# A kernel of eight blocks, changed in its output projections, causal convolution, mixture stages, delta memory and the loads of its heads

**Profiler page.** The page is one execution under the profiler, slowest core; times in us unless marked ns, Lnnn a source line. Parts: engine busy times, 40 slices in busy tenths (PEclk is TensorE's granted clock), DMA queues, the critical chain, the costliest instruction groups (busy, mean ns, idle before and its releaser), DMA issues. The chain is left out here.

```text
span 6683.5 us, 116265 instructions
## 1 busy us (share of the span) xinstructions
PE 5189.7 (78%) x33128; PEld 2961.2 (44%) x33129; DVE 4409.3 (66%) x10077; ACT 3569.9 (53%) x6862; POOL 1684.0 (25%) x5172
## 2 busy tenths in 40 slices
PE   7996678977998779979564666667666665799978
PEld 4684565843443434436332333333333333344456
DVE  5434795346776678841585888888888885788631
ACT  2132222212656246633236999999999993266622
POOL 0303002030000000000004676666676671000000
PEclk9898897988999889989786877777777777899989
DMA  2231002335443454520021111111111112635320
GB/s 91 92 112 51 0 0 73 118 99 129 74 73 62 146 95 79 82 73 1 12 94 59 34 34 36 32 35 35 32 35 35 32 29 69 164 62 84 52 64 26
DMA packets 322231, 418.59 MB, mean 63 GB/s; under 512 B 61665, under 2 KB 208994, under 8 KB 321570
## 3 DMA queue, kind: packets, MB, share of 16 engines
q1 hardware_dynamic: 309282, 377.45, 23.9%
q0 software_dynamic: 12288, 33.57, 1.6%
HBM read 257.57 MB, written 152.04 MB: 61 GB/s over the span
## 5 line engine op out<-in xcount | busy, mean ns | idle before, releaser
L2505 ACT ACTIVATE attn_b_heads_signs<-attn_b_heads_scores,attn_b_heads_at_now 128x256 bf16<-128x256 f32 (+6 forms) x1792 | 1465.1, 819 | 67.5 <-POOLq L2646 29.6
L2017 ACT ACTIVATE ffn_heads_pt<-ffn_heads_sct 128x1024 f32<-128x1024 f32 (+3 forms) x768 | 588.7, 811 | 347.8 <-PE ffn_heads_sct L1948 266.7
L2397 PE MATMUL attn_b_heads_sc<-attn_b_heads_ka,attn_b_heads_qa 96*128 96x512 bf16 (+3 forms) x768 | 319.5, 499 | 472.1 <-DVE attn_b_heads_scores L2684 366.8
L2070 DVE TENSOR_REDUCE ffn_heads_nmax<-ffn_heads_sc 128x1 f32<-128x512 f32 (+1 forms) x896 | 582.7, 687 | 117.8 <-PE ffn_heads_sc L1922 67.5
L1919 PE MATMUL ffn_heads_sc<-ffn_heads_ks,ffn_heads_qs 96*128 96x512 bf16 (+3 forms) x1536 | 484.7, 344 | 71.8 <-DMA ffn_heads_v<-v_rows 62.9
L2739 DVE MAX8 attn_b_heads_below<-attn_b_heads_sc 128x8 f32<-128x256 f32 (+6 forms) x448 | 371.4, 834 | 120.2 <-issue 85.9
L2684 DVE TENSOR_SCALAR_CACHE_REDUCE attn_b_heads_scores<-attn_b_heads_sc 128x128 f32<-128x128 f32 (+7 forms) x512 | 373.4, 757 | 89.9 <-PE attn_b_heads_sc L2400 75.9
L1944 PE MATMUL ffn_heads_sct<-ffn_heads_qs,ffn_heads_ks 99*128 99x512 bf16 (+3 forms) x1536 | 408.7, 328 | 6.2 <-DMA ffn_heads_qs<-ffn_heads_mrow 3.5
L2017 ACT ACTIVATE attn_a_heads_pt<-attn_a_heads_sct 128x1024 f32<-128x1024 f32 (+3 forms) x384 | 295.8, 811 | 189.6 <-PE attn_a_heads_sct L1948 147.1
L2716 DVE TENSOR_SCALAR_CACHE_REDUCE attn_b_heads_above<-attn_b_heads_scores,attn_b_heads_below 128x256 bf16<-128x256 f32 (+6 forms) x448 | 363.1, 872 | 41.3 <-POOL attn_b_heads_below L2623 41.3
L2523 ACT ACTIVATE attn_b_heads_pt<-attn_b_heads_sct 128x512 f32<-128x512 f32 x576 | 335.6, 593 | 82.8 <-PE attn_b_heads_sct L2451 81.3
(11 more groups left out here) (441 smaller groups left out, 12166.1 us busy)
## 6 DMA issues: line engine op xcount, KB each, us to landing
qk<-ffn_qkv_part SPq DMA_DIRECT2D x96, 256.0 KB, 2.5
ffn_heads_qs<-qk SPq DMA_DIRECT2D x192, 128.0 KB, 4.5
ffn_heads_ks<-qk SPq DMA_DIRECT2D x192, 128.0 KB, 7.1
ffn_xs<-rows_sorted SPq DMA_DIRECT2D x36, 512.0 KB, 4.2
products_sorted<-ffn_y SPq DMA_DIRECT2D x36, 512.0 KB, 3.2
v_rows<-ffn_qkv_vt SPq DMA_DIRECT2D x8, 2048.0 KB, 8.3
ffn_heads_v<-v_rows SPq DMA_DIRECT2D x32, 512.0 KB, 8.8
qk<-attn_a_qkv_part SPq DMA_DIRECT2D x48, 256.0 KB
```

What stands on the lines that cost most here:

```text
L2017: nc.scalar.activation(pt[:, j % PT, 2 * p:2 * p + 2, 0:nb * P], sct[:, p, :, 0:nb * P], ACT.Exp).then_inc(pt_full, 1)
L2070: last = nc.vector.tensor_reduce(flat[:, first:second + 1:step], sc[:, bank, 0:len(fill) * w].rearrange("p (n k) -> p n k", k=w), AX.X, AL ...
L2397: last = nc.tensor.matmul(sc[:, n % 2, lo:hi], q[:, t * P:(t + 1) * P], k[:, lo:hi], start=True, stop=not has and not more)
L2505: last = nc.scalar.activation(signs[:, OFF[t] - P:OFF[t + 1] - P], scores[:, h % 4, OFF[t]:OFF[t + 1]], ACT.Sign, bias=at_now[:, h % 4, 0, ...
```

**Timings so far.**

- median of 3 runs: 6692.36 us
- the profiled execution's own time: 6685.28 us
- its span: 6683.5 us
- mean granted TensorE clock: 0.86
- TensorE busy: 5189.7 us (78%)
- VectorE busy: 4409.3 us (66%)
- ScalarE busy: 3569.9 us (53%)
- GpSimd busy: 1684.0 us (25%)

**Reference program.**

```python
x = x + holographic(_layernorm(x), w_qkv, w_out)
x = x + shared_and_routed(_layernorm(x), ...)        # mixture, first time
x = x + delta_memory(_layernorm(x), W_k, W_v, W_q)
x = x + shared_and_routed(_layernorm(x), ...)        # mixture, second time
x = x + dense_attention(_layernorm(x), w_qkv, b_qkv, w_out, b_out)
x = x + l1_ffn(_layernorm(x), ...)                   # causal attention, then an MLP
x = x + topk_attention(_layernorm(x), ...)           # convolution, rotation, top-k
x = x + l1_ffn(_layernorm(x), ...)

# mixture, xf = rows of 256
shared = silu(xf @ sw1) * (xf @ sw3) @ sw2
s = sigmoid(xf @ router_w.T); topk_idx = top_k(s + router_bias, 2)
routed = sum over the two chosen experts of gate * (gelu(xf @ ew1[e]) @ ew2[e])
# delta memory, per step
k_norm = k_t / (norm(k_t, axis=-1) + 1e-06)          # 32 blocks of 8
delta = v_t - einsum('bnij,bnj->bni', S, k_norm)
S = tanh(S + einsum('bni,bnj->bnij', delta, k_norm))
Sq = einsum('bnij,bnj->bni', S, q_t); out = Sq * silu(Sq)
# every attention: 16 heads of 16; at its end
out = softmax(...) @ v                               # sums of the exponentials divide here
return out @ w_out (+ bias)
# before the projections of the top-k attention, on q, k and v
out = kernel[0] * padded[:, 0:s]
for i in range(1, 4): out = out + kernel[i] * padded[:, i:i + s]
```

**Modification.** In each output projection the inverted sums no longer pass through DRAM: they stay on 64 partitions, and TensorE multiplies them with a matrix of ones and zeros, so that PSUM holds each head's inverse on its 16 partitions; y has 4 PSUM banks instead of 8. The convolution and the transposition become one TensorE product of the rows with a band matrix that holds the taps, with a second small product for the three rows that reach over a tile's edge. In the mixture the first shared block's up products are issued between the router's transposes, the ranks are turned into places after that block's down products, the down products have 2 PSUM banks instead of 4, and 32 gathered tiles fit instead of 16. In delta memory keys are normalised group by group beside the projections, and the last passes take four tiles at a time. In the heads of dense and causal attention the values have their own semaphores, the first values' load follows the second quad's q and k, and the third quad's loads follow the first quad's rows of maxima. The diff, cut to its core:

```diff
...
-    HSR, GR = 6, 16
+    HSR, GR = 6, 32
...
-        NU = 2 * SC
+        NU, BESIDE = 2 * SC, 3
         first, second = list(range(EARLY)), list(range(EARLY, NB))
 
-        def in_turn(ks, up_half, down):
-            up_half(ks[0], 0)
-            up_half(ks[0], 1)
+        def in_turn(ks, up_half, down, started=False):
+            if not started:
+                up_half(ks[0], 0)
+                up_half(ks[0], 1)
...
+            def up_one(k, u):
+                n = k * NU + u
+                w, m = (w1s, w3s)[u % 2], u // 2
+                if n >= 4:
+                    pe.wait_ge(up_free[n % 4], n // 4)
+                for c in range(DC):
+                    last = nc.tensor.matmul(up[:, n % 4, :], w[:, c, m * P:(m + 1) * P], xt[:, c, k * BLK:(k + 1) * BLK],
+                                            start=(c == 0), stop=(c == DC - 1))
+                last.then_inc(up_full, 1)
+
             for i in range(NT // 2):
                 if i >= 2:
                     pe.wait_ge(xt_full, i - 1)
@@ -540,6 +551,10 @@
                 last.then_inc(tr_full, 1)
                 if i == 1:
                     pe.wait_ge(router_in, 16 * len(loads))
+                if i == BESIDE:
+                    pe.wait_ge(shared_in, 16 * len(shared))
+                if 0 <= i - BESIDE < NU:
+                    up_one(0, i - BESIDE)
...
-                    if n >= 4:
-                        pe.wait_ge(dn_used, n - 3)
+                    if n >= 2:
+                        pe.wait_ge(dn_used, n - 1)
                     for m in range(SC):
-                        last = nc.tensor.matmul(dn[:, n % 4, 0:D], hs[:, (k * SC + m) % HSR, t * P:(t + 1) * P], w2s[:, m, :],
+                        last = nc.tensor.matmul(dn[:, n % 2, 0:D], hs[:, (k * SC + m) % HSR, t * P:(t + 1) * P], w2s[:, m, :],
...
-            def up_first(k, half):
-                up_half(k, half)
-                if (k, half) == (first[0], 1):
+            def down_first(k):
+                down(k)
+                if k == first[0]:
                     count_before()
 
-            def down_first(k):
-                if k == first[0]:
-                    pe.wait_ge(before_read, 1)
-                down(k)
-
-            pe.wait_ge(shared_in, 16 * len(shared))
-            in_turn(first, up_first, down_first)
-
+            in_turn(first, up_half, down_first, started=True)
+
+            pe.wait_ge(before_read, 1)
...
+                if i > BESIDE and (i - BESIDE) % 2 and (i - BESIDE) // 2 < SC:
+                    gate_one(0, (i - BESIDE) // 2)
...
+                if k >= NB - SC:
+                    product_one(0, k - NB + SC)
...
+            def down_first(k):
+                down(k)
+                if k == first[0]:
+                    places()
+                    gates()
+
+            in_turn(first, up_half, down_first, started=True)
...
+            def roots(k):
+                act.wait_ge(ss_full, k + 1)
+                group = norm[:, k * UN * NBK:(k + 1) * UN * NBK]
+                nc.scalar.activation(group, group, ACT.Sqrt).then_inc(root_full, 1)
...
+                    if j == 1 and i >= 1:
+                        roots(i - 1)
...
+            def unit_keys(k):
+                group = norm[:, k * UN * NBK:(k + 1) * UN * NBK]
+                dve.wait_ge(root_full, k + 1)
+                nc.vector.tensor_scalar(group, group, 1e-6, None, ALU.add)
+                dve.drain()
+                nc.vector.reciprocal(group, group)
+                dve.drain()
+                dve.wait_ge(pj_used, ONE + 1 + (k + 1) * UN)
+                keys = kvq[:, k * UN:(k + 1) * UN, 0, :].rearrange("p t (n e) -> p t n e", e=BK)
+                inverse = group.rearrange("p (t n a) -> p t n a", n=NBK, a=1).to_broadcast([P, UN, NBK, BK])
+                nc.vector.tensor_tensor(keys, keys, inverse, ALU.mult)
...
-            dve.drain().then_inc(ss_full, 1)
-            dve.wait_ge(root_full, 1)
-            nc.vector.tensor_scalar(norm[:], norm[:], 1e-6, None, ALU.add)
-            dve.drain()
-            nc.vector.reciprocal(norm[:], norm[:])
-            dve.drain()
-            for t in range(NT):
-                k = kvq[:, t, 0, :].rearrange("p (n e) -> p n e", e=BK)
-                r = norm[:, t * NBK:(t + 1) * NBK].rearrange("p (n a) -> p n a", a=1).to_broadcast([P, NBK, BK])
-                nc.vector.tensor_tensor(k, k, r, ALU.mult)
+                dve.drain().then_inc(ss_full, 1)
+                if i >= 1:
+                    unit_keys(i - 1)
+            unit_keys(NG - 1)
...
-            for t in range(NT):
-                nc.scalar.activation(kvq[:, t, 2, :], kvq[:, t, 1, :], ACT.Silu).then_inc(silu_done, 1)
+            for t in range(0, NT, GROUP):
+                nc.scalar.activation(kvq[:, t:t + GROUP, 2, :], kvq[:, t:t + GROUP, 1, :], ACT.Silu).then_inc(silu_done, 1)
...
+        shifts = st.sb("shifts", [P, P + 2 * REACH])
+        band = st.sb("band", [P, 3, P + REACH])
+        conv = st.sb("conv", [P, 2, 3, DC, S])
...
-            def transposes(b):
+            def columns_of(b):
                 if b >= 2:
                     pe.wait_ge(val_free, (b - 1) * HT)
                 for t in range(TB):
-                    n = t // 2
-                    if t % 2 == 0 and n >= 2:
-                        pe.wait_ge(tr_free, b * HT + n - 1)
                     pe.wait_ge(row_full, b * TB + t + 1)
                     for c in range(DC):
-                        k0 = (c * 2 + t % 2) * P
-                        last = nc.tensor.transpose(tp[:, n % 2, k0:k0 + P], xrow[:, t, c * P:(c + 1) * P], core.ident[:])
-                    if t % 2:
+                        m = t * DC + c
+                        if m >= 2:
+                            pe.wait_ge(tr_free, b * HC + m - 1)
+                        to = tp[:, m % 2, 0:3 * P].rearrange("p (i t) -> p i t", i=3)
+                        last = nc.tensor.matmul(to, xrow[:, t, c * P:(c + 1) * P], band[:, :, 0:P], start=True, stop=(t == 0))
+                        if t:
+                            last = nc.tensor.matmul(to[:, :, 0:REACH], xrow[:, t - 1, c * P:(c + 1) * P],
+                                                    band[:, :, P:P + REACH], start=False, stop=True)
                         last.then_inc(tr_full, 1)
...
+            pe.wait_ge(band_full, 1)
+            columns_of(0)
+            pe.wait_ge(w_in, 16)
+            project(0, 0)
+            project(0, 1)
             pe.wait_ge(small_in, 16 * len(loads))
...
-                if b:
-                    act.wait_ge(conv_full, b * 3)
-                for n in range(HT):
-                    act.wait_ge(tr_full, b * HT + n + 1)
-                    nc.scalar.activation(xt[:, :, PAD + n * 2 * P:PAD + (n + 1) * 2 * P],
-                                         tp[:, n % 2, :].rearrange("p (c t) -> p c t", c=DC), ACT.Copy).then_inc(tr_free, 1)
-                act.drain()
-
-            def first_tap(b, i):
-                if b and i < 2:
-                    act.wait_ge(sc_full, b * N)
-                if b and i == 2:
-                    act.wait_ge(val_full, b * HT)
-                nc.scalar.activation(conv[:, i], xt[:, :, 0:S], ACT.Identity, scale=taps[:, i, 0:1]).then_inc(tap_full, 1)
...
-            def convolve(b, i):
-                dve.wait_ge(tap_full, b * 3 + i + 1)
-                for j in range(1, 4):
-                    for c in range(DC):
-                        nc.vector.scalar_tensor_tensor(out=conv[:, i, c, :], in0=xt[:, c, j:j + S],
-                                                       scalar=taps[:, i, j:j + 1], in1=conv[:, i, c, :],
-                                                       op0=ALU.mult, op1=ALU.add)
+            def bands():
+                dve.wait_ge(taps_in, 3 * 16)
+                dve.wait_ge(shifts_set, 1)
+                for back in range(REACH + 1):
+                    shifted = shifts[:, REACH - back:REACH - back + P + REACH]
+                    for i in range(3):
+                        tap = taps[:, i, REACH - back:REACH - back + 1]
+                        if back == 0:
+                            last = nc.vector.tensor_scalar(band[:, i, :], shifted, tap, None, ALU.mult)
+                        else:
+                            last = nc.vector.scalar_tensor_tensor(out=band[:, i, :], in0=shifted, scalar=tap,
+                                                                  in1=band[:, i, :], op0=ALU.mult, op1=ALU.add)
                     last = dve.drain()
-                last.then_inc(conv_full, 1)
+                last.then_inc(band_full, 1)
...
-                convolve(b, 0)
                 if b:
                     third(b - 1, 3)
-                convolve(b, 1)
-                convolve(b, 2)
...
+            def load_values(at_quad, slot):
                 sp.dma_start(v[:, slot], v_dram[bass.ds(at_quad * 4, 4), :, :].rearrange("h p e -> p h e")
-                             ).then_inc(qk_in[slot], 16)
```

(146 more changed lines are left out.)

114 lines of the change are left out of this document (52 added, 62 removed).

**Effect.** Run time went down by 0.63%.

| | before | after |
|---|---|---|
| median of the runs made together | 6693.11 us (4 runs) | 6649.47 us (4 runs, 6645.93 to 6652.24) |
| the profiled execution's own time | 6685.28 us | 6645.93 us |
| its span | 6683.5 us | 6644.1 us |

The ratio is 0.9937, with a 95% interval of 0.9924 to 0.9949: 43.6 us gained. The forecast was 196 us, and its range, 6450 to 6560 us, does not hold the time.

A forecast was written before the change was run, and what follows sets the result against it. It held that no one engine bounds the program and priced each stage by its last-ending wait: savings of 67, 68, 32, 17 and 12 us sum to 196 us off 6692, giving 6496 us, range 6450 to 6560.

The forecast's parts named there:

- took 89 us away and put 21 us against them: Convolution: VectorE's 89.2 us of taps go, band products come to TensorE, partly newly on the path; 68 us saved.
- TensorE's lower clock after idle stretches: Projections and convolution: added TensorE products run at the lower clock; with a delayed scatter, 6707 us; slower 0.01.
- faster was by far the likeliest outcome: Whole kernel: chances given were faster 0.97, same 0.02, slower 0.01.
- Convolution, forecast -68 us: Convolution stage: VectorE's taps become TensorE band products, 68 us saved.
- 89 us of taps leave VectorE, some 10 to 12 us a batch come to TensorE: Convolution: 89.2 us of taps replaced by 16 band products of 0.65 us per batch, with small partners.
- Output projections, forecast -67 us: Four output projections: inverses stay on chip, TensorE sets the pace, about 50 us instead of 66.8 each.
- the 16.8 forecast: Each output projection, first reciprocal to last addition: 16.8 us saved.
- Delta memory, forecast -17 us: Delta memory: 10.8 us of key scaling, root and reciprocal (some 6 us guessed) move under projections, tail grouped; 17 us.
- Mixtures, forecast -32 us: Two mixtures: TensorE sets the shared blocks' part; eight early units save 14 us each, deeper gather a few more.
- a few: Two mixtures: the deeper gather saves a few us beyond 14 us each, within 32 us in all.
- the strongest way to a slower kernel, a later scatter: Mixtures: delayed scatter ends behind early blocks; with low-clock products, gains lost and 15 us more; slower 0.01.
- Dense heads, forecast -12 us: Three heads' stages: first scores no longer wait for the values' load, about 4 us each, 12 us.

**Why the prediction of 6496 us was wrong.**

The main cause: in the convolution, the mixtures and the heads the forecast took an engine's busy time or its largest wait for what the stage hangs on, without a row that says so, and in the convolution it did not count in full what the moved work costs the engine that takes it over. The largest part, 50 of the missing 152 us, is the convolution: TensorE took on 35 us and shed 53 us of waiting, where the forecast took 89 us away and put 21 us against them. The kernel went from 6693 to 6649 us, 44 us instead of 196. In the stages, the two profiled executions show -31 us in the output projections, -18 in the convolution, -7 in the mixtures, +9 in the delta memory and +8 in the dense heads; forecast were -67, -68, -32, -17 and -12. The prediction named TensorE's lower clock after idle stretches as its way to a slower kernel, but put it at nothing in the sum. That faster was by far the likeliest outcome was right; the size and the range were not.

**Convolution, forecast -68 us, measured -18 us; the largest miss.** The step that failed is "89 us of taps leave VectorE, some 10 to 12 us a batch come to TensorE". Both terms were mis-sized. The row behind the 89 us says that VectorE had all of the taps' work to do and hardly waited ahead of it; it does not say that TensorE waited for it. Before the change TensorE waited for the taps 35.1 us by name, and its time without work in the stage fell by 53.0 us in all; the other 36 us of the taps did not show. And the band products with their small partners held TensorE for 66.1 us, 16.5 us a batch, in place of 14.8 us of transposes. Even where they run without a pause at the full clock a pair takes 0.87 us, 13.9 us a batch; in the first pairs after a wait it takes up to 1.7 us. TensorE's busy time in the stage rose by 35.0 us, less than the 51 us of new work because its other products ran at a higher clock (0.83 in the stage, 0.74 before); its other time fell by 53.0 us, and the sum is the 18 us. Moving the next batch's band products behind the last projection took 10.3 us more off the stage (283.4 us): the order was a smaller part, and with it the stage stays 40 us longer than forecast.

**Output projections, forecast -67 us, measured -31 us.** The chain was read rightly: the inverted sums no longer pass through memory, and the first normalisation starts 8.8 us after the first reciprocal instead of 22.6 us. But the prediction's sum for the time from first reciprocal to last addition (7 us of reciprocals, 14 of spreads by TensorE, 28 of output products, about 50) was priced from products at the full clock. After the long pause at the stage's start the granted clock was 0.50 (1.2 GHz) and the 16 first records of the spread took 0.88 us each and more, against 0.46 us later: 14.35 us instead of 7.4 us, and 1.5 us more on the first 32 records of the output products, 8.71 against 7.17 us (each product leaves two records). So the spreads took 21.8 us instead of 14 and the output products 30.0 instead of 28, while the reciprocals held TensorE up for 4.6 us instead of 7; with the last addition that makes 56.7 us. No run removed the low clock, so its price is read from rows and not from an experiment. The sums, now one load, also came 1.9 us later from the stage's start (3.8 instead of 1.9 us), so that the first stage gained 8.2 us of the 16.8 forecast. The Trainium skill, "TensorE: Matmul & The Clock Gate", Part 1 (the clock gate), says that TensorE idles at 1.2 GHz and comes to 2.4 GHz through sustained work. By that rule the trace agrees on the two levels; it does not on the rise. With four extra products before the first spread, 21 us of products without a pause ran at a granted clock of 0.50, the stages were no shorter (60.7, 62.2, 61.5, 62.1 us), and the clock rose only under the next products, which have 128 rows of weights instead of 64. In the kernel before, the same 128-row products after a pause of 31.9 us had the full clock 5 us after their start. Whether the rows are the reason is open.

**Delta memory, forecast -17 us, measured +9 us.** Moving the keys' scaling under the projections was right, the place was not. The 2.5 us of scaling stood before the next group's rows in VectorE's order. In one group TensorE then paused 4.2 us, its clock was 0.50 behind the pause, and one tile's four products took 5.37 us instead of 2.75 us; over the second to eighth group its waits for rows were 26.9 us, and 12.1 us with the scaling moved. With the scaling put after the rows, and nothing else changed, the stage took 120.1 instead of 146.3 us and the kernel 6619.8 us. So the order alone costs 26 us. Without it the forecast 17 us would have been met, 15.1 us in the projections and some 2 us in the recurrence; some 6 us of those 17 were a guess by the prediction's own words, so that would have been partly luck.

**Mixtures, forecast -32 us, measured -7 us.** The forecast read ScalarE's largest wait, for the first products of the shared blocks. That wait did fall, from 267.5 to 246.0 us, but the stage hangs on GpSimd's 64 indirect transfers, one every 1.27 us, which place the rows for the experts, and on another 64 that gather the products. The early products did not shorten these 81 us; they began 3.4 us later, since the places come later on VectorE, and TensorE then waited 8.9 us for sorted rows. With the whole order of before (no early start, places earlier, 4 PSUM banks for the down products) and the deeper gather the two stages took 401.2 and 401.6 us and the kernel 6639.5 us: the three changes together cost 5.5 and 6.4 us, and the early start was not tried apart from the other two. With the early start and the old gather they took 417.5 and 417.8 us: the deeper gather gives 10.8 and 9.8 us, where the forecast counted a few. With 16 tiles GpSimd's gather takes 91 us and holds one pause of some 10 us, with 32 it takes 81.3 us. The mechanism named as the strongest way to a slower kernel, a later scatter, is there, at 3.4 us instead of 15 us and more.

**Dense heads, forecast -12 us, measured +8 us.** The forecast took the wait of 62.9 us in two stages for the values' load and counted 4 us saved in each of three, a size for which it had no row. The values' load was named by the profile as what ended the first wait only because it was the last of the first loads. Without it the wait ends on the keys, 1 us earlier in each of two stages (61.0 against 62.9 us). Putting the old load order back did not bring the old stage lengths back (564.8, 553.3, 557.2 us), so the 8 us are not the loads' order. Of the 8 us, 3.1 are the middle stage's, which took 550.6 to 559.2 us in the programs with the same code there, so they show nothing; 5.2 are the last one's. In that last stage the kernel before had 15 instruction transfers of 16 KB and no gap of over 1 us at the loop's turns; the changed kernel and all six variants of it had 42 and three gaps of 1.8 to 2.7 us on TensorE, ahead of which the profile shows nothing that it waits for. In the other two heads' stages the kernel before had 42 transfers and such gaps as well. The three gaps add up to 6.0 us where the stage grew by 5.2 us, so they are large enough, but no run changed the code's place alone, and the cause is argued and not shown. The Trainium skill, "Runtime: NRT & Kernel Launch", section "Instruction fetch mechanics", says that instructions come in blocks of 16 KiB and that a branch to a block not held makes the engine wait for it. The trace agrees as far as it goes, 0.69 MB in 42 transfers and, in the last stage, gaps of this kind only at the turns of the loop.

**What to carry to other kernels.**

Before work is moved off an engine, look up how long the engine that ends the stage waits for that work by name, and which later waits the work stands in front of: here 35 us by name and 53 us in all came off, not the 89 us of busy time. Then add the moved work, 66 us here in place of 15, to the engine that receives it. When small work is put under a longer stage, put it behind what another engine waits for next: 2.5 us in the wrong place in each of seven groups cost 26 us, through the pause and the low clock behind it. Price TensorE's first products after a pause from rows at the low clock.

**What the runs showed of the hardware.**

- 21 us of TensorE products without a pause, with 64 rows of weights and 128 x 512 results, stayed at a granted clock of 0.50; it was 0.81 in the next 9 us, under products with 128 rows, and then 1.00. The DMA share was 0.00 in the last 4 us of the 21.
- At the start of the last dense heads' stage after the change, TensorE's products with 96 to 128 rows ran at a granted clock of 0.50 (5776 to 5816 us), with TensorE busy 5.8, 8.9, 9.5 and 8.6 of each 10 us; it was 0.99 in the next 10 us, all of them busy.
- In delta memory a pause of 4.2 us was followed by 6 us at 0.50, after 0.98 in the 9 us before, and then by 0.97.
- An indirect transfer takes GpSimd 0.95 or 0.96 us in the median, and one starts every 1.25 us (gather) or 1.27 us (scatter), in both kernels and all six variants: 64 scatters in 81.5 to 82.2 us. Where 16 gathered tiles fit and not 32, one pause of some 10 us comes on top.
- In the last dense heads' stage TensorE's loop had no gap over 1 us at its turns in the kernel before (15 instruction transfers in the stage) and three in the changed kernel (42 transfers), which went with 5 us of 541; the other two stages of the same function had 42 transfers in both kernels.
